# The handover from attention to the feed-forward layer: input added by TensorE, half transposes in four banks

## What was changed

The input of tile 1 is added by TensorE (`add_input`, a float32 product of the identity with the input, accumulated on the projection); VectorE takes tile 1's moments straight from PSUM and ScalarE copies the sum to SBUF. `norm` is split: VectorE subtracts the mean (`centre`), ScalarE scales and rounds to the high half (`high_of`), VectorE makes the low half in one operation (`low_of`). For tiles 0 and 1 the high and low halves are transposed apart, into four banks; ScalarE copies the high halves, VectorE the low ones, and the low halves are waited for in the middle of the first gate product. The ten matmuls on zeros become one. The moments of tiles 2 and 3 and their norms are spread between the `hidden` operations, and their transposes follow gate products 5 and 6 in place of 3 and 4. `c_last` is twice as wide, zeroed by GpSimd in the prologue, and the back transposes write all 128 partitions.

```diff
+        chain.link(nc.gpsimd.memset(d["c_last"][:], 0.0))
         nc.gpsimd.memset(consts_probe[:], 0.0).then_inc(d["ids_ready"], 1)
...
-    c_last = sb("c_last", [P, T, 2, GH * HD])
+    c_last = d["c_last"] = sb("c_last", [P, T, P // (GH * HD), GH * HD])
...
+    XT_HIGH, XT_LOW = (7, 3), (4, 1)
...
-    FILLS = (4, 3, 3)
+    LAST_PLACE = P // (GH * HD) - 2
+    FILLS = 1
...
         def moments(t):
             dve.wait_ge(wo_done, t + 1)
-            nc.vector.tensor_tensor(y[:, t, :], ps[:, WO[t % 2], 0:D], x_sb[:, t, :], ALU.add
-                                    ).then_inc(y_ready, 1)
-            dve.wait_ge(y_ready, t + 1)
-            chain.link(nc.vector.bn_stats(stats[:], y[:, t, :]))
+            if t == 1:
+                src = ps[:, WO[t], 0:D]
+            else:
+                src = y[:, t, :]
+                nc.vector.tensor_tensor(src, ps[:, WO[t % 2], 0:D], x_sb[:, t, :], ALU.add).then_inc(y_ready, 1)
+                dve.wait_ge(y_ready, t + 1)
+            moments_of = nc.vector.bn_stats(stats[:], src)
+            if t == 1:
+                moments_of.then_inc(second_read, 1)
+                dve.wait_ge(second_read, 1)
+            else:
+                chain.link(moments_of)
...
-        def norm(t):
-            dve.wait_ge(rstd_ready, t + 1)
+        def centre(t):
+            dve.wait_ge(y_ready, t + 1)
             if t >= 2:
                 dve.wait_ge(xs_ready, t - 1)
-            chain.link(nc.vector.tensor_scalar(ys[:, t % 2], y[:, t, :], mean_var[:, t % 2, 0:1],
-                                               rstd[:, t % 2:t % 2 + 1], ALU.subtract, ALU.mult))
-            if t >= 2:
-                dve.wait_ge(xt_done, t - 1)
-            chain.link(nc.vector.tensor_copy(x_hl[:, t % 2, 0, :], ys[:, t % 2]))
-            nc.vector.tensor_tensor(x_hl[:, t % 2, 1, :], ys[:, t % 2], x_hl[:, t % 2, 0, :],
-                                    ALU.subtract).then_inc(xs_ready, 1)
+            nc.vector.tensor_scalar(yc[:, t % 2], y[:, t, :], mean_var[:, t % 2, 0:1], None, ALU.subtract
+                                    ).then_inc(centred, 1)
+
+        def low_of(t):
+            dve.wait_ge(rstd_ready, t + 1)
+            dve.wait_ge(centred, t + 1)
+            dve.wait_ge(hi_ready, t + 1)
+            nc.vector.scalar_tensor_tensor(out=x_hl[:, t % 2, 1, :], in0=yc[:, t % 2], scalar=rstd[:, t % 2:t % 2 + 1],
+                                           in1=x_hl[:, t % 2, 0, :], op0=ALU.mult, op1=ALU.subtract
+                                           ).then_inc(xs_ready, 1)
+
+        def copy_low(t):
+            dve.wait_ge(xt_done, UPTO + t + 1)
+            nc.vector.tensor_copy(x_T[:, C:2 * C, P * t:P * t + P], transposed(XT_LOW[t], C)).then_inc(low_copied, 1)
...
-        norm(0)
-        norm(1)
+        centre(0)
+        centre(1)
+        low_of(0)
+        low_of(1)
+        copy_low(0)
+        copy_low(1)
         moments(2)
+        hidden(0)
+        centre(2)
+        hidden(1)
         moments(3)
-        hidden(0)
-        norm(2)
-        hidden(1)
-        norm(3)
         hidden(2)
-        for n in range(3, NF):
+        centre(3)
+        low_of(2)
+        hidden(3)
+        low_of(3)
+        for n in range(UPTO + 2, NF):
             hidden(n)
...
+        def copy_second():
+            act.wait_ge(second_read, 1)
+            act.wait_ge(y_ready, 1)
+            nc.scalar.copy(y[:, 1, :], ps[:, WO[1], 0:D]).then_inc(y_ready, 1)
+
+        def high_of(t):
+            act.wait_ge(rstd_ready, t + 1)
+            act.wait_ge(centred, t + 1)
+            if t >= 2:
+                act.wait_ge(xt_done, 2 * UPTO)
+            nc.scalar.activation(x_hl[:, t % 2, 0, :], yc[:, t % 2], ACT.Identity, scale=rstd[:, t % 2:t % 2 + 1]
+                                 ).then_inc(hi_ready, 1)
+
+        def copy_high(t):
+            act.wait_ge(xt_done, t + 1)
+            nc.scalar.copy(x_T[:, 0:C, P * t:P * t + P], transposed(XT_HIGH[t], C)).then_inc(xt_copied, 1)
...
-        copy_x(0)
-        copy_x(1)
+        copy_second()
+        high_of(0)
+        high_of(1)
+        copy_high(0)
+        copy_high(1)
         for n in range(N):
             gates(n)
-            if n in (3, 4):
-                copy_x(n - 1)
+            if n in (2, 3):
+                high_of(n)
+            if n in (5, 6):
+                copy_x(n - 3)
...
-                last = nc.tensor.matmul(ps[ROWS, BACK[pair], P * v:P * v + P],
+                last = nc.tensor.matmul(ps[:, BACK[pair], P * v:P * v + P],
...
+        def add_input(t):
+
+            nc.tensor.matmul(ps[:, WO[t], 0:D], d["id32"], x_sb[:, t, :], start=False, stop=True).then_inc(wo_done, 1)
+
+        def transpose_half(t, part):
+            pe.wait_ge((hi_ready, xs_ready)[part], t + 1)
+            for c in range(C):
+                last = nc.tensor.transpose(transposed((XT_HIGH, XT_LOW)[part][t], C)[:, c, :],
+                                           x_hl[:, t, part, P * c:P * c + P], d["id_16"][:])
+            last.then_inc(xt_done, 1)
...
                 for i in range(2 * C):
+                    if (n, part, i) == (0, 0, C):
+                        pe.wait_ge(low_copied, UPTO)
...
         project(1, 1)
+        add_input(1)
         back_transpose(1)
...
-        fill(FILLS[0])
-        transpose_x(0)
-        fill(FILLS[1])
-        transpose_x(1)
-        fill(FILLS[2])
+        for part in range(2):
+            for t in range(UPTO):
+                transpose_half(t, part)
+        fill(FILLS)
         gate_up(0)
...
-            if n in (3, 4):
-                transpose_x(n - 1)
+            if n in (5, 6):
+                transpose_x(n - 3)
```

More of the change, by code:

```diff
@@ L957, in feed_forward @@
     sil, hidden_T, squares, sq_sum = pieces[0:2], pieces[2:5], pieces[5:7], pieces[7]
-    ys = sb("ys", [P, 2, D])
+    yc = sb("yc", [P, 2, D])
     x_hl = sb("x_hl", [P, 2, 2, D], F16)
@@ L984, in feed_forward @@
     xs_ready = sem("xs_ready")
+    centred = sem("centred")
+    hi_ready = sem("hi_ready")
+    low_copied = sem("low_copied")
+    second_read = sem("second_read")
     xt_done = sem("xt_done")
@@ L1015, in sync, with transposed @@
         sp.wait_ge(o_out, 16 * T)
+    def transposed(bank, n):
+        return ps[:, bank, 0:P * n // 2].bitcast(F16).rearrange("p (j i) -> p j i", i=P)
     def constant(i):
@@ L1070, in normalise @@
             chain.link(nc.vector.reciprocal(over, heads[:, :, HD]))
-            nc.vector.tensor_tensor(c_last[:, first:first + n // GH, group, :].rearrange("p t (h e) -> p t h e", e=HD),
+            nc.vector.tensor_tensor(c_last[:, first:first + n // GH, LAST_PLACE + group, :].rearrange("p t (h e) -> p t h e", e=HD),
                                     heads[:, :, 0:HD].rearrange("p (t h) e -> p t h e", h=GH),
@@ L1160, in copy_last @@
                            ).then_inc(last_c, 1)
+        def copy_second():
[12 more added lines that the diff above has]
+            nc.scalar.copy(x_T[:, 0:C, P * t:P * t + P], transposed(XT_HIGH[t], C)).then_inc(xt_copied, 1)
         def copy_x(t):
-            act.wait_ge(xt_done, t + 1)
-            nc.scalar.copy(x_T[:, :, P * t:P * t + P],
-                           ps[:, XT, 0:D].bitcast(F16).rearrange("p (j i) -> p j i", i=P)).then_inc(xt_copied, 1)
+            act.wait_ge(xt_done, UPTO + t + 1)
+            nc.scalar.copy(x_T[:, :, P * t:P * t + P], transposed(XT, 2 * C)).then_inc(xt_copied, 1)
         def gates(n):
@@ L1227, in project @@
             last = nc.tensor.matmul(ps[:, WO[t % 2], 0:D], cT[:, c, P * t:P * t + P],
-                                    d["wo"][:, c, :], start=(c == 0), stop=(c == C - 1))
-            if c == C - 1:
+                                    d["wo"][:, c, :], start=(c == 0), stop=(c == C - 1 and t != 1))
+            if c == C - 1 and t != 1:
                 last.then_inc(wo_done, 1)
@@ L1235, in fill @@
                 nc.tensor.matmul(ps[:, FILL_BANK, :], d["idle"][:, 0:P], d["idle"][:], start=True, stop=True)
+        def add_input(t):
[6 more added lines that the diff above has]
+            last.then_inc(xt_done, 1)
         def transpose_x(t):
             pe.wait_ge(xs_ready, t + 1)
-            if t >= 1:
-                pe.wait_ge(xt_copied, t)
+            pe.wait_ge(xt_copied, t)
             for j in range(2 * C):
@@ L1263, in down @@
             if n == 0:
-                pe.wait_ge(y_ready, T)
+                pe.wait_ge(y_ready, T - 1)
             if n == NF:
```

## The computation

```python
x = L0_attn_hidden_states                       # (8, 512, 256)
x = x + attn(layernorm(x), wq, wk, wv, wo, rel_pos)
x = x + ffn(layernorm(x), w_gate_up, w_proj)
# ffn: ternary weights per group of 64
gu = x @ wq_gu.T; gate, up = split(gu, 2)       # 1024 each
h = silu(gate) * up
hn = h * rsqrt(mean(h * h) + eps)
out = hn @ wq_p.T
```

## Where the time went without the edit

| what | us |
|---|---|
| time, median of 3 | 189.29 |
| the profiled execution: its time | 188.84 |
| its span on the slowest core (cores 184.9 to 187.1) | 187.1 |
| TensorE busy in the span | 175.2 (94%) |
| VectorE, ScalarE, GpSimd busy | 142.7, 108.8, 105.9 |
| mean granted TensorE clock of the cores | 0.993 to 1.000 |

### Profiler output for the unedited kernel

How to read it: one execution, slowest core, us unless ns; L and a number is a source line. 1 busy time by engine, 2 the same in 40 slices (tenths; PEclk the granted TensorE clock), 3 DMA queues, 4 the chain that set the end, 5 groups by cost and what they waited for, 6 DMA issues and landing times.

```text
span 187.1 us, 5562 instructions; the slowest of 8 cores (184.9 to 187.1 us)
## 1 busy us (share of the span) xinstructions
PE 175.2 (94%) x2193; PEld 91.2 (49%) x2193; DVE 142.7 (76%) x384; ACT 108.8 (58%) x169; POOL 105.9 (57%) x175
## 2 busy tenths in 40 slices
PE   2989999999999999999999999999989999999992
PEld 1754533232445344444444434444433658888881
DVE  1847985888999999999999999999991597123212
ACT  2125213254759869979979799667788134542430
POOL 5630654162358979989899998889400124433341
PEclk9999999999999999999999999999999999999997
DMA  5759433706462331724425343001000000001001
GB/s 122 222 19 160 131 102 109 212 29 176 155 201 71 118 95 31 208 87 103 145 94 153 113 127 121 30 7 66 26 4 0 0 4 0 0 0 60 0 2 56
DMA packets 9099, 15.70 MB, mean 84 GB/s; under 512 B 1544, under 2 KB 5937, under 8 KB 9073
## 3 DMA queue, kind: packets, MB, share of 16 engines
q1 hardware_dynamic: 7697, 11.63, 23.1%
q0 software_dynamic: 944, 3.41, 5.9%
q10 hardware_dynamic: 432, 0.30, 0.7%
HBM read 10.72 MB, written 3.67 MB: 77 GB/s over the span
## 4 chain that ended last, share of the span: by engine, by line
PE 69%; DVE 14%; issue 5%; ACT 4%; DMA 4%; POOL 2%; POOLq 0%; DVEq 0%; ACTq 0%
PE ps L886 11%; PE ps L864 11%; DVE ps L774 9%; PE ps L917 9%; PE ps L1255 7%; PE ps L1268 7%; PE ps L896 4%; PE ps L617 3%; DMA q_op<-max_rows 2%; PE ps L642 2%; ACT probs L815 2%; PE ps L924 2%; PE ps L1227 2%; PE ps L273 2%; PE ps L871 1%
## 5 line engine op out<-in xcount | busy, mean ns | idle before, releaser
L774 DVE CUSTOM_DVE_ANT_0 ps<-ps,toep 128x512 f32<-128x512 f32 x128 | 85.4, 718 | 5.3 <-PE ps L864 4.1
L815 ACT ACTIVATE probs<-ps 128x1024 f32<-128x1024 f32 x64 | 64.9, 1025 | 21.8 <-PE ps L896 21.1
L864 PE MATMUL ps<-k_op,q_op 72*32 72x512 bf16 x480 | 44.0, 381 | 0.2
L886 PE MATMUL ps<-q_op,k_op 123*32 123x512 bf16 x512 | 39.8, 380 | 1.2 <-ACT probs L815 0.7
L917 PE MATMUL ps<-probs,v_st 128*16 128x512 f32 x256 | 33.2, 592 | 0.0
L864 PEld LDWEIGHTS ps<-k_op,q_op 72*32 72x32 bf16 x480 | 12.8, 94 | 22.6 <-DVE row_max L774 11.8
L896 PEld LDWEIGHTS ps<-near_t,hot 96*32 96x32 bf16 x512 | 14.3, 96 | 13.4 <-issue 5.0
L896 PE MATMUL ps<-near_t,hot 96*32 96x160 bf16 (+2 forms) x512 | 20.6, 228 | 0.0
L886 PEld LDWEIGHTS ps<-q_op,k_op 123*32 123x32 bf16 x512 | 13.2, 96 | 13.7 <-issue 4.7
L1114 DVE TENSOR_TENSOR probs<-probs,ps 128x256 f32<-128x256 f32 x16 | 6.7, 420 | 15.3 <-PE ps L1255 13.7
L774 DVE DVE_READ_ACCUMULATOR2_ANT row_max<- 128x1 f32 x128 | 18.3, 143 | 0.0
(11 more groups left out here) (129 smaller groups left out, 241.3 us busy)
## 6 DMA issues: line engine op xcount, KB each, us to landing
q_op<-parts_scr SPq DMA_DIRECT2D x8, 288.0 KB
k_op<-parts_scr SPq DMA_DIRECT2D x24, 96.0 KB
w_raw<-in_w_gu POOLq DMA_DIRECT2D x4, 512.0 KB, 5.9
parts_scr<-split SPq DMA_DIRECT2D x12, 128.0 KB, 3.0
ctx_scr<-ctx_sb SPq DMA_DIRECT2D x6, 256.0 KB, 4.0
w_raw<-in_w_p POOLq DMA_DIRECT2D x2, 512.0 KB, 6.4
wqk<-in_wqk_t SPq DMA_DIRECT2D x2, 384.0 KB, 6.5
x_sb<-in_x SPq DMA_DIRECT2D x2, 256.0 KB, 4.1
```

The source lines that it names most:

```text
L774: nc.vector.tensor_tensor_reduce(out=ps[:, bank, :], in0=ps[:, bank, :], in1=toep[:, P * qt:P * qt + S][:, ::-1], scale=1.0, scalar=-3.0e3 ...
L815: nc.scalar.activation(probs[:, T * pair + kt], ps[:, bank:bank + 2, :], ACT.Exp).then_inc(exp_done, 1)
L864: last = nc.tensor.matmul(ps[c:c + STRIP, bank_of("tile", u, i), :], q_op[0:QK_ROWS, head, P * qt + c:P * qt + c + STRIP], k_op[0:QK_ROWS, ...
L886: last = nc.tensor.matmul(ps[c:c + STRIP, shift_bank(u, kt) + s, :], k_op[0:ALL_ROWS, head, P * kt + c:P * kt + c + STRIP], q_op[0:ALL_ROW ...
```

## Expected

TensorE's start into the first gate product, with VectorE's chain ahead of it, was taken to set the end: 189.29 us less 1.4 for the earlier gate plus 0.1 allowed gives about 188.0 us, range 187.4 to 188.9.

## On the chip

The kernel now needs 0.78% less time.

The changed kernel takes 188.12 us (median of 20 runs) against 189.78 us (20 runs of the kernel before beside it). The ratio is 0.9922, 95% interval 0.9902 to 0.9942: 0.8% faster.

The account below looks back on a forecast made before the run.

Parts of the forecast that it names:

- What the start gains reaches the end: From the first gate product on: TensorE has hardly a gap, so an earlier start there shortens the whole time equally.
- The gate starts 1.4 us sooner: TensorE's first gate product: predicted to start near 151.7 us, once the low halves are copied, 1.4 us sooner.
- VectorE's chain runs ahead of the start: Before the gate product: tile 1's addition (0.41 us), moments, six norm operations until 151.85, then second transposes, 0.59 us copy.
- It fits with little room, I allow 0.1 us: Tile 2's moments ahead of the first hidden product: done at 153.4, TensorE wants it at 153.6; 0.1 us allowed.
- The strongest way to slower is the clock: TensorE idling before the gate might drop the clock to 1.2 GHz, losing about 2 us: 189.9 us; slower 0.06.
- The prologue's memset costs nothing: GpSimd's memset in the prologue: falls before a long GpSimd idle time, so it costs nothing.

## Review

### Why the forecast was near, and what it left out

**Cause.** The change is 0.8% faster (ratio 0.9922, 0.9902 to 0.9942) because TensorE's first gate product starts 1.62 us sooner after attention ends (9.15 in place of 10.77 us, counted from the start of ScalarE's last table load) and because most of that is kept: the last VectorE operation starts 1.38 us sooner. Two ways lead to the gate product. One is VectorE's from tile 1's input to its low half: with the addition put back on VectorE the kernel ended 0.44 us later, with the high halves put back there 0.37 us later. The other leads from the halves through transposes and copies: with whole transposes through a single PSUM bank, copied by ScalarE alone, it ended 1.26 us later, which is nearly all of the gain, although VectorE's chain stayed short. And the room behind the gate product had to be made too: with the moments of tiles 2 and 3 put together again the gate started as early, yet the end came 1.19 us later. What was not run is the reverse, four banks behind VectorE's old chain, nor the later places of the transposes of tiles 2 and 3 alone.

**"What the start gains reaches the end."** Held for 1.38 of 1.62 us. On core 3 the gate and up products take 2.04 us in place of 1.92, because they wait for the low halves in their middle, and the first down product loses 0.10 us. From there on nothing is lost: TensorE is busy in all of the 20 us from 160 to 180 in both traces.

**"The gate starts 1.4 us sooner."** Mis-sized: it was 1.62, and the start is no longer the place where the whole wait ends. I let the gate product wait until both engines had copied, VectorE the low halves last, at 9.37 us after the table load. That copy did end at 9.43. But the product begins on the high halves, at 9.15, and waits 0.23 us for the low ones once it is under way. On the way there the terms were off by little: two high halves took 0.91 us where I had about 0.8, ending at 8.14 where I had 8.07; each low half starts some 0.13 us behind its high half, a gap that I left out, so the second low half ended at 8.76, not 8.57; ScalarE's two copies took 0.65 us together where I allowed 0.8. Counted to the first down product the gain is 1.49, at the end 1.38, where the sum had 1.3. The errors nearly cancelled, and that part of the nearness is luck.

**"VectorE's chain runs ahead of the start."** Half the story, and the step that was missing. I summed VectorE's six norm operations, the second transposes and one copy, and this sum was right for the kernel before. But the second transposes there had more to wait for, in the trace of the kernel before (first a row of the timeline, then one of the chain):

```profile
151.31 0.59 ACT L1164 COPY xnT<-ps 128x512 f16<-128x512 f16 x1 [2.80 <-PE ps L1242]
```

```profile
151.27 0.65 PE ps L1235 x3
```

The copy of the first transposes out of their bank ended at 151.90 and three products on zeros at 151.92, against the low half's end at 151.85: three limits within 0.07 us. My sum for the changed kernel took the four banks into account without a price of their own. The kernel with whole transposes in a single bank shows 1.26 us for it; the same with a second bank gets 0.66 of them back, and the other 0.60 belong to copying halves on two engines and beginning with the high ones.

**"It fits with little room, I allow 0.1 us."** This was for tile 2's moments, which stand on VectorE ahead of the first hidden product. Right: the first down product took 0.97 in place of 0.87 us. The room is as small as it looked; with tile 3's moments there too the first hidden product came 1.19 us later (11.75 in place of 10.56 us after the table load) and the down product 1.20.

**"The strongest way to slower is the clock."** It did not happen to the changed kernel: the granted clock is 1.00 in every 2 us from 142 to 168 us on all eight cores. I feared it because nine of ten products on zeros were gone, and that number alone does not decide it: the changed kernel, too, has one left. In the kernel before, with only one product on zeros left, TensorE idled 1.83 of 2.83 us ahead of the gate, the granted clock behind it was 0.52 on a core, near the lower of its two levels, and as low on four of eight cores, and the kernel was 1.0% slower (1.0101, 1.0054 to 1.0149). Where the clock fell it cost 1.66 us, where I had reckoned with 2. The changed kernel fills that place with work: TensorE ends its projections 0.33 us later (8.18 in place of 7.85 us after the table load), four half transposes start one by one as their halves come, and in the 2.83 us ahead of the gate it is busy for 2.60, as here (core 3 after; us, busy us of PE, PEld, DVE, ACT, POOL, clock, DMA share, GB/s):

```profile
148.92:151.75 2.83, 2.60 (x17) 1.70 (x16) 2.18 (x9) 2.11 (x6) 1.07 (x2) 1.00 0.00 0
```

I had expected half a microsecond of idling there; it is 0.23 us. So the old products on zeros were worth some 1% to the old order of work; the new one kept its clock without nine of them, and was not run with them. The Trainium skill, page "TensorE: Matmul & The Clock Gate", section "A second HAM failure mode: psum-queue depth-cycling", tells of a kernel in which "the PE micro-idles between MM groups frequently enough that HAM oscillates", HAM being the monitor that sets the granted clock. The trace of the kernel before with one product on zeros agrees in that the clock fell to 0.52 behind gaps of 0.77 us and less; it fell there once on each of the four cores and came back, and did not swing to and fro.

**"The prologue's memset costs nothing."** It isn't seen: the table load starts at 140.46 to 143.01 us on seven cores after, 140.21 to 142.33 before, a spread in which a small cost would not be seen. It was not tried alone.

### What to carry to other kernels

When a chain of several engines ends in one start, look for a second path that ends within a few hundredths of a microsecond of it, above all a buffer that is written, copied and written again; shortening the other alone may give almost nothing (here VectorE's chain, shortened in front of the single bank, brought 0.12 of 1.38 us), and the prices of single parts put back, which here add up to 3.26 us, are not shares of the gain. An earlier start is only worth what the next engine in order can follow: check what stands ahead of the first operation behind it. Before products on zeros are taken out, ask what work stands in their place, and look at the granted clock of every core, not of one.

### What was not expected of the hardware

- In the kernel before with one product on zeros the granted clock fell though no gap ahead of the gate product was longer than 0.77 us, and did so on four of eight cores with the same work: idle 1.83 of 2.83 us ahead of the gate. In the changed kernel with whole transposes in one bank and one product on zeros TensorE idled 1.46 of 2.46 us before the gate and all eight cores kept 1.00. What separates the two was not tried further.
- In the same run the four cores whose clock fell all ended 1.66 us late, though their first down products started between 1.25 and 1.58 us late.
- VectorE's statistics instruction, the first of the moments, took 0.42 us from PSUM and 0.43 us from SBUF: taking the sum straight from PSUM cost nothing.
